# A graph-attention layer on one core: x loaded through ScalarE's queue, more product buffers, folded columns in PSUM, four late tiles, blank rows last

## The edit

The loads of x move from SyncE's queue to ScalarE's, each issued when the tile two before it has been transposed. GpSimd's products get six buffers, four of them in the third adj buffer, so that the first load of that buffer waits for their sums. The folded columns and a copy of a2 lie in a free bank of PSUM; VectorE adds up all of GpSimd's products first and then makes its own. Four tiles instead of three get late scores, with five buffers of transposed x. The searches begin a step later and run at 13 tiles in 10 steps instead of 9 in 7. W_out is loaded after ten adj tiles, and all blank rows are stored behind the last adj load.

```diff
@@ -74,8 +74,8 @@
         gather_and_finish(nc, x, stage, w_hi, w_lo, b_out, seq_d, rec_d, out, identf, N, D, NT, KT, ROW)
 
 
-LATE = 3
-TURNED = 4
+LATE = 4
+TURNED = 5
 
 
 def project_search_sort(nc, x, adj, w_seq, a1, a2, w_out, seq_d, rec_d, stage, identf, ones, powers, max_s2, ctrl,
@@ -95,7 +95,11 @@
 
     def found(p):
 
-        return min(NT, 9 * (p - LATE) // 7 + 1) if p > LATE else 0
+        return min(NT, 13 * (p - LATE) // 10 + 1) if p > LATE else 0
+
+    def late_ps(t):
+
+        return seq_ps[:, LATE % 2, t, 0:2 * HEADS] if t < 3 else seq_ps[:, 1 - LATE % 2, 2, 0:2 * HEADS]
 
     LAST = next(p for p in range(NT) if found(p + 1) == NT)
 
@@ -111,7 +115,6 @@
 
         w = stage[:, :, :]
         avec = sb("avec", [P, 2, DH], F32)
-        wa = sb("wa", [P, KT, 2, HEADS], F32)
         product = sb("product", [P, HEADS, DH], F32)
         blank = sb("blank", [P, ROW // 4], F32)
         xin = sb("xin", [P, 2, D], F32)
@@ -122,7 +125,9 @@
         adj_in = sb("adj_in", [P, ADJS, N], F32)
         number = sb("number", [P, N], F32)
         unused = sb("unused", [P, N], BF16)
-        products = unused[:, :].bitcast(F32).rearrange("p (b h d) -> p b h d", b=2, h=HEADS)
+        products = [b.rearrange("p (b h d) -> p b h d", h=HEADS, d=DH)[:, j, :, :]
+                    for b, m in ((adj_in[:, 2, :], 4), (unused[:, :].bitcast(F32), 2)) for j in range(m)]
+        RP = len(products)
         cand = sb("cand", [P, 3, 8 * QUARTERS], F32)
         seq = sb("seq", [P, 2, SEQ], F32)
         slots = sb("slots", [P, NT, SLOTS], F32)
@@ -177,6 +182,9 @@
 
         xT_ps = ps("xT_ps", [P, 2, KT // 2, P], F32)
         seq_ps = ps("seq_ps", [P, 2, 3, 512], F32)
+        bank = seq_ps[:, 1 - LATE % 2, 2, :]
+        a_own = bank[:, 0:DH].rearrange("p (o d) -> p o d", o=1)
+        wa = bank[:, DH:DH + KT * 2 * HEADS].rearrange("p (k s h) -> p k s h", k=KT, s=2)
         spare = (LAST + 2) % 2
         place_ps = seq_ps[:, spare, 0:2, 0:HC]
         count_ps = seq_ps[:, spare, 2, 0:KEYS]
@@ -188,6 +196,8 @@
         a_mul = sem("a_mul")
         a_mul_own = sem("a_mul_own")
         a_sum = sem("a_sum")
+        a_sum_own = sem("a_sum_own")
+        a_banked = sem("a_banked")
         w_high = sem("w_high")
         w_split = sem("w_split")
         wa_high = sem("wa_high")
@@ -233,9 +243,9 @@
             pool.wait_ge(a_in, 32)
             for k in range(KT):
                 pool.wait_ge(w_in[k], 16)
-                if k >= 2:
-                    pool.wait_ge(a_sum, 2 * (k - 1))
-                pool.tensor_tensor(products[:, k % 2, :, :], w[:, k, :].rearrange("p (h d) -> p h d", h=HEADS),
+                if k >= RP:
+                    pool.wait_ge(a_sum, k - RP + 1)
+                pool.tensor_tensor(products[k % RP], w[:, k, :].rearrange("p (h d) -> p h d", h=HEADS),
                                    avec[:, 1:2, :].broadcast_to([P, HEADS, DH]), ALU.mult).then_inc(a_mul, 1)
             pool.wait_ge(number_made, 2)
             for t in range(NT):
@@ -272,11 +282,6 @@
 
         @block.sync
         def _(sp):
-            def load_x(t):
-                if t >= 2:
-                    sp.wait_ge(x_turned, t - 1)
-                sp.dma_start(xin[:, t % 2, :], x[t * P:(t + 1) * P, :]).then_inc(x_in[t % 2], 16)
-
             def load_adj(t):
                 if t >= ADJS:
                     sp.wait_ge(searched, t - ADJS + 1)
@@ -285,26 +290,23 @@
 
             sp.dma_start(avec[:, 0, :], a2.partition_broadcast(P)).then_inc(a_in, 16)
             sp.dma_start(avec[:, 1, :], a1.partition_broadcast(P)).then_inc(a_in, 16)
-            load_x(0)
             for k in range(KT):
                 sp.dma_start(w[:, k, :], w_seq[k * P:(k + 1) * P, :]).then_inc(w_in[k], 16)
-            load_x(1)
-            for t in range(ADJS):
+            load_adj(0)
+            load_adj(1)
+            sp.wait_ge(a_sum, KT)
+            load_adj(2)
+            for t in range(ADJS, NT):
                 load_adj(t)
-            for p in range(2, NT):
-                load_x(p)
-                for t in range(found(p - 2) + ADJS, min(NT, found(p - 1) + ADJS)):
-                    load_adj(t)
-                if p == LAST:
+                if t == 10:
                     sp.wait_ge(w_split, KT)
-                    sp.wait_ge(a_sum, 2 * KT)
+                    sp.wait_ge(a_sum_own, KT)
                     sp.dma_start(stage[:, :, :], w_out.rearrange("(k p) d -> p k d", p=P)).then_inc(w_out_in, 16)
-                    sp.wait_ge(blank_made, 1)
-                if p >= LAST:
-                    for t in range((p - LAST) * NT // (NT - LAST), (p - LAST + 1) * NT // (NT - LAST)):
-                        sp.dma_start(seq_d[N + t * P:N + (t + 1) * P, :].rearrange("p (r c) -> p r c", r=4),
-                                     blank[:, :].rearrange("p (o c) -> p o c", o=1).broadcast_to([P, 4, ROW // 4])
-                                     ).then_inc(blank_out, 16)
+            sp.wait_ge(blank_made, 1)
+            for t in range(NT):
+                sp.dma_start(seq_d[N + t * P:N + (t + 1) * P, :].rearrange("p (r c) -> p r c", r=4),
+                             blank[:, :].rearrange("p (o c) -> p o c", o=1).broadcast_to([P, 4, ROW // 4])
+                             ).then_inc(blank_out, 16)
             sp.wait_ge(blank_out, 16 * NT)
             sp.wait_ge(w_out_in, 16)
 
@@ -336,15 +338,17 @@
                                   xT_hi[:, buf, :, :].rearrange("p (b k) i -> p b k i", b=2),
                                   ALU.subtract).then_inc(xT_copied, 1)
 
+            def add_products(k):
+                dve.wait_ge(a_mul, k + 1)
+                dve.tensor_reduce(wa[:, k, 1, :], products[k % RP], AX.X, ALU.add).then_inc(a_sum, 1)
+
             def fold(k):
                 if k:
-                    dve.wait_ge(a_sum, 2 * k)
+                    dve.wait_ge(a_sum_own, k)
                 dve.tensor_tensor(product[:, :, :], w[:, k, :].rearrange("p (h d) -> p h d", h=HEADS),
-                                  avec[:, 0:1, :].broadcast_to([P, HEADS, DH]), ALU.mult).then_inc(a_mul_own, 1)
-                dve.wait_ge(a_mul, k + 1)
-                dve.tensor_reduce(wa[:, k, 1, :], products[:, k % 2, :, :], AX.X, ALU.add).then_inc(a_sum, 1)
+                                  a_own.broadcast_to([P, HEADS, DH]), ALU.mult).then_inc(a_mul_own, 1)
                 dve.wait_ge(a_mul_own, k + 1)
-                dve.tensor_reduce(wa[:, k, 0, :], product[:, :, :], AX.X, ALU.add).then_inc(a_sum, 1)
+                dve.tensor_reduce(wa[:, k, 0, :], product[:, :, :], AX.X, ALU.add).then_inc(a_sum_own, 1)
 
             def search(t):
                 dve.wait_ge(is_numbered, t + 1)
@@ -463,15 +467,19 @@
             copy_xT(1)
             for k in range(2, KT):
                 w_low(k)
-            dve.wait_ge(a_in, 32)
+            dve.wait_ge(a_banked, 1)
+            for k in range(KT):
+                add_products(k)
+                if k == 3:
+                    copy_xT(2)
             for k in range(KT):
                 fold(k)
-                if k == 2:
-                    copy_xT(2)
+                if k == 3:
+                    copy_xT(3)
             dve.wait_ge(wa_high, 1)
-            dve.scalar_tensor_tensor(w_lo[:, :, D:SEQ], wa[:, :, :, :].rearrange("p k s h -> p k (s h)"), W_LIFT,
+            dve.scalar_tensor_tensor(w_lo[:, :, D:SEQ], wa.rearrange("p k s h -> p k (s h)"), W_LIFT,
                                      w_hi[:, :, D:SEQ], ALU.mult, ALU.subtract).then_inc(wa_split, 1)
-            for p in range(2, NT):
+            for p in range(3, NT):
                 if p + 1 < NT:
                     copy_xT(p + 1)
                 for t in range(found(p), found(p + 1)):
@@ -527,7 +535,7 @@
                     mm.then_inc(seq_done, 1)
 
             def late_scores(t):
-                out = seq_ps[:, LATE % 2, t, 0:2 * HEADS]
+                out = late_ps(t)
                 for k in range(KT):
                     pe.matmul(out, xT_hi[:, t, k, :], w_hi[:, k, D:SEQ], start=(k == 0), stop=False)
                     pe.matmul(out, xT_hi[:, t, k, :], w_lo[:, k, D:SEQ], start=False, stop=False)
@@ -574,9 +582,14 @@
                 act.wait_ge(w_in[k], 16)
                 act.activation(w_hi[:, k, 0:D], w[:, k, :], ACT.Copy, scale=W_LIFT).then_inc(w_high, 1)
 
+            def load_x(t):
+                act.dma_start(xin[:, t % 2, :], x[t * P:(t + 1) * P, :]).then_inc(x_in[t % 2], 16)
+
             def high(t):
                 buf = t % TURNED
                 act.wait_ge(x_turned, t + 1)
+                if t + 2 < NT:
+                    load_x(t + 2)
                 if t >= TURNED:
                     act.wait_ge(seq_done, t - TURNED + 1)
                 act.copy(xT_hi[:, buf, :, :].rearrange("p (b k) i -> p b k i", b=2), xT_ps[:, :, :, :]).then_inc(xT_high, 1)
@@ -607,15 +620,19 @@
 
             def evacuate_late(t):
                 act.wait_ge(late_done, t + 1)
```

(15 more changed lines are left out.)

## The program it belongs to

```python
seq = (x @ W_seq).reshape(N, H, DH)
score1 = jnp.einsum('nhd,d->hn', seq, a1)
score2 = jnp.einsum('nhd,d->hn', seq, a2)
scores = jax.nn.leaky_relu(score1[:, :, None] + score2[:, None, :], negative_slope=0.2)
scores = scores + (1.0 - adj)[None, :, :] * -65500.0
attn = jax.nn.softmax(scores, axis=-1)
hidden = jnp.einsum('hij,jhd->ihd', attn, seq).reshape(N, D_IN)
hidden = jax.nn.elu(hidden @ W_out + b_out)
out = _layernorm(x + hidden, axis=-1)
```

## The kernel as it stood

| what | value |
|---|---|
| median of 3 runs | 1272.06 us (1271.34 to 1272.66) |
| the profiled execution | 1272.39 us, span 1270.3 us |
| busy over the span | PE 84%, DVE 73%, POOL 66%, ACT 30% |
| TensorE waits for the split of the folded columns (L532 <- DVE L472) | 17.7 us, once |
| last evacuation of a projection starts (L603) | 456.33 us |
| the next stage's first load | 474.93 us |

### Its profile

How to read it: one execution, slowest core, us unless ns; L and a number is a source line. 1 busy time by engine, 2 the same in 40 slices (tenths; PEclk the granted TensorE clock), 3 DMA queues, 4 the chain that set the end, 5 groups by cost and what they waited for, 6 DMA issues and landing times.

```text
span 1270.3 us, 17640 instructions
## 1 busy us (share of the span) xinstructions
PE 1066.7 (84%) x6888; PEld 713.3 (56%) x6888; DVE 924.9 (73%) x1387; ACT 377.9 (30%) x442; POOL 843.5 (66%) x474
## 2 busy tenths in 40 slices
PE   4759999899987831981999999999999999888693
PEld 2346666666654521981566666666666666556461
DVE  4986686567755507953688888888989898988662
ACT  4045456455632111006122222222121212111122
POOL 2869998988970460005468878888888888887601
PEclk9979999999998975995999999999999999999897
DMA  8228988797899918537567888888888989888501
GB/s 365 100 93 291 333 306 289 275 347 291 305 366 296 303 69 273 159 109 229 167 218 261 265 290 273 282 273 297 274 297 288 308 277 296 292 285 269 172 33 66
DMA packets 100755, 316.93 MB, mean 249 GB/s; under 512 B 10919, under 2 KB 44711, under 8 KB 96580
## 3 DMA queue, kind: packets, MB, share of 16 engines
q0 software_dynamic: 49376, 171.59, 40.9%
q1 hardware_dynamic: 46260, 127.23, 29.5%
q10 hardware_dynamic: 5040, 17.04, 3.4%
HBM read 271.52 MB, written 51.97 MB: 255 GB/s over the span
## 4 chain that ended last, share of the span: by engine, by line
PE 28%; DVE 13%; issue 6%; ACT 2%; DMA 2%; POOL 1%; DVEq 1%; SPq 0%; POOLq 0%
PE z_ps L1213 15%; PE accT L1191 11%; DVE near L1092 7%; DVE stage L1106 2%; DVE stage L1111 2%; DMA near<-seq_scratch,rec 2%; ACT hT_hi L1242 1%; ACT near L1230 1%; PE z_ps L1207 1%; DVEq L1118 1%; DVE stats L1117 1%; POOL near L1005 1%; DMA b_two<-in_L_gnn_b_out_dram 0%; POOL out_dram L1022 0%; DVE mv L1119 0%
## 5 line engine op out<-in xcount | busy, mean ns | idle before, releaser
L1005 POOL DMA_INDIRECT near<-seq_scratch,rec x271 | 378.2, 1396 | 102.5 <-issue 71.1
L1191 PE MATMUL accT<-identf,near 128*128 128x128 f32 x2168 | 288.9, 277 | 65.5 <-DVE near L1092 64.1
L1191 PEld LDWEIGHTS accT<-identf,near 128*128 128x128 f32 x2168 | 252.4, 143 | 136.4 <-DVE near L1092 96.8
L1092 DVE TENSOR_TENSOR near<-near,weight 128x1024 f32<-128x1024 f32 x271 | 322.6, 1218 | 1.1
L243 POOL TENSOR_TENSOR adj_in<-adj_in,number 128x4096 f32<-128x4096 f32 x32 | 283.3, 8889 | 30.9 <-DMA adj_in<-in_adj_dram 30.9
L521 PE MATMUL seq_ps<-w_hi,xT_hi 128*128 128x352 f16 (+1 forms) x744 | 232.1, 321 | 0.2 <-DVE w_lo L327 0.2
L521 PE MATMUL seq_ps<-w_lo,xT_hi 128*128 128x352 f16 (+1 forms) x744 | 231.8, 320 | 0.0
L1213 PE MATMUL z_ps<-w_out_hi,hT_hi 128*128 128x512 f16 x512 | 195.8, 382 | 0.0
L1213 PE MATMUL z_ps<-w_out_lo,hT_hi 128*128 128x512 f16 x512 | 195.1, 381 | 0.0
L524 PE MATMUL seq_ps<-w_hi,xT_lo 128*128 128x352 f16 (+1 forms) x744 | 157.1, 319 | 0.0
L352 DVE MAX8 cand<-adj_in 128x8 f32<-128x1024 f32 x128 | 147.1, 1211 | 0.5
(11 more groups left out here) (182 smaller groups left out, 1115.4 us busy)
## 6 DMA issues: line engine op xcount, KB each, us to landing
adj_in<-in_adj_dram SPq DMA_DIRECT2D x32, 2048.0 KB, 9.4
seq_scratch<-blank SPq DMA_DIRECT2D x32, 520.0 KB
xin<-in_x_dram SPq DMA_DIRECT2D x32, 512.0 KB, 11.4
values<-seq_scratch SPq DMA_DIRECT2D x4, 4096.0 KB, 14.9
seq_scratch<-seq ACTq DMA_DIRECT2D x29, 520.0 KB, 7.2
near<-seq_scratch,rec POOLq DMA_INDIRECT x271, 5.9
stage<-in_L_gnn_W_seq_dram SPq DMA_DIRECT2D x8, 512.0 KB, 9.4
stage<-in_L_gnn_W_out_dram SPq DMA_DIRECT2D x1, 4096.0 KB, 23.2
```

The source lines that it names most:

```text
L1005: pool.indirect_dma_start(near[:, ring(i, s), :], None, seq_d, bass.IndirectOffsetOnAxis(ap=rec[:, TILES[i], s:s + 1].bitcast(U32), axis=0 ...
L1092: dve.tensor_tensor(rows, rows, weight[:, i % 2, s, :].rearrange("p (h o) -> p h o", o=1).broadcast_to([P, HEADS, DH]), ALU.mult).then_inc ...
L1191: mm = pe.matmul(accT[:, par, c, :], near[:, ring(i, s), c * P:(c + 1) * P], identf[:, :], start=(s == 0 and c % 4 == 0), stop=(s == COUNT ...
```

## Measured

New time over old: 0.9695, so faster.

The changed kernel takes 1231.17 us (median of 4, 1230.06 to 1235.18) where the kernel before takes 1272.36 us (median of 4): a ratio of 0.9695, 95% interval 0.9672 to 0.9719, 41.2 us less. Its profiled execution took 1235.18 us, span 1233.1 us. The next stage's first load moved from 474.93 to 435.90 us, 39.0 us earlier; what follows took 795.4 us of the span before and 797.2 after. So the whole difference is in the first stage.

The account below looks back on a forecast made before the run. TensorE was taken to pace the first stage when nothing stops it, with GpSimd and DMA close behind; 18 + 24 x 0.7 = 35 us plus about 3 for blank rows gave 1272 - 38 = 1234 us, range 1216 to 1256.

Parts of the forecast that it names:

- 18 us at the start: First stage up to turn(5): folded columns in PSUM and x on ScalarE's queue bring it to about 77 us from 95.89.
- 17 over 24 tiles: Steady tiles up to project(28), which ranking follows: 12.2 us each instead of 12.9, written as 24 x 0.7.
- 3 for the blank rows: End of the first stage: about 3 us more gained where late x loads stood behind blank rows.
- The strongest way to the slow side: Three-buffer adj chain falls behind on full DMA engines, stops TensorE through xT_lo, delays blank rows past scatters; about 1280 us.
- they move with it by 18 + 24 x 0.7: The 32 record scatters, still 42 us, follow the ranking after project(28) and so start 35 us earlier.
- pace of 12.2 us a tile: 28 tiles after turn(5): 12.2 us each against 12.9 before, TensorE alone needing about 11.7.
- the prediction's measure: Time per tile over the 28 tiles after turn(5), for the kernel before (456 - 94)/28 = 12.9 us.
- TensorE's own 11.7 us: Steady tiles: TensorE alone would need about 11.7 us per tile.
- gaps in GpSimd's supply of adj: Steady tiles: 1.3 adj tiles per projection ask 11.6 us of GpSimd without a gap; before, it waited 30.9 us for adj.
- average of 12.9 us a tile: Kernel before, 28 tiles after turn(5): (456 - 94)/28 = 12.9 us each, the base for the steady gain.

## Afterwards

### Why the prediction's number was right, and what in its account was not

The first stage by legs, each cut from the splits of x tiles 5, 27 and 28, the first scatter and the next stage's first load (us):

| kernel | to tile 5 | 5 to 27 | 27 to 28 | 28 to scatter | scatter to next stage | next stage |
|---|---|---|---|---|---|---|
| before | 95.9 | 274.2 | 23.1 | 35.0 | 46.8 | 474.9 |
| changed | 73.7 | 263.8 | 11.6 | 40.3 | 46.5 | 435.9 |
| before, with x on ScalarE's queue | 91.4 | 253.9 | 12.2 | 33.5 | 46.6 | 437.6 |
| changed, with x back on SyncE's queue | 73.7 | 278.6 | 31.3 | 40.3 | 46.6 | 470.4 |
| before, with the blank rows behind the last load of x | 96.8 | 273.2 | 11.6 | 33.5 | 53.2 | 468.3 |
| changed, with the folded columns in SBUF | 94.0 | 262.1 | 12.0 | 40.3 | 46.6 | 455.0 |
| changed, with W_out behind all of adj | 73.7 | 256.1 | 11.6 | 40.3 | 46.6 | 428.3 |
| changed, with half of GpSimd's numbering | 73.8 | 256.2 | 11.8 | 40.3 | 46.7 | 428.8 |

**The main cause** is the queue of the loads of x. With that moved alone, and the blank rows thereby last, the kernel took 1235.6 us, a ratio of 0.9696 against 0.9695 for the whole change. With everything but that, 1266.9 us (0.9949). On SyncE's queue a load of x stood behind adj loads that wait for a search, W_out and blank stores. SyncE's queue in the kernel before, in a step with two searches and around the first blank stores, and the split of tile 28, which waits for ScalarE's part of the tile and that for TensorE, which waited 11.1 us for x:

```profile
126.24 6.49 SPq L284 DMA_DIRECT2D adj_in<-in_adj_dram  x2
132.78 0.60 SPq L278 DMA_DIRECT2D xin<-in_x_dram  x1
...
352.42 25.33 SPq L305 DMA_DIRECT2D seq_scratch<-blank  x6
377.80 1.94 SPq L278 DMA_DIRECT2D xin<-in_x_dram  x1
```

```profile
393.18 1.23 DVE L335 TENSOR_TENSOR xT_lo<-xT_ps,xT_hi 128x1024 f16<-128x1024 f32 x1 [15.88 <-ACT xT_hi L582]
```

With x on ScalarE's queue the stage saves 4.5 us up to tile 5, 20.3 from 5 to 27, where TensorE had waited 17.1 us for x and showed a granted clock of 0.99 against 1.00, 10.9 between 27 and 28, where one split had waited 15.9 us, and 1.5 before the scatters. The x loads themselves hardly became faster: their median from issue to landing went from 11.4 to 9.6 us (10.0 in the changed kernel). They are issued earlier. The Trainium skill says as much under "DMA: Bandwidth & Descriptors", section "Issuing engines are not separate DMA queues": DMAs started by different engines run on the same 16 DMA engines and interleave. It adds that starting them on several engines only saves the starting engine's time. Here the measurement goes further: a start also stood behind loads that waited for a search and behind blank stores, and moving it was worth 36 us of 1272. With the blank rows alone moved behind x the kernel took 1266.4 us, so 31 of the 36 us came only with x out of the adj loads' way. Whether x needs a queue of its own for that, or only an earlier place on SyncE's, no run tells.

**The time, 1234 us, was right** (1231.2), and so was the sum up to the scatters (38 us forecast, 38.8 measured), but not its terms. Forecast were 18 us at the start, 17 over 24 tiles and 3 for the blank rows. The legs of the changed kernel gave 22.2 up to tile 5, 10.4 from 5 to 27, 11.5 between 27 and 28, and took back 5.3 before the scatters. That these add up to 38.8 is luck. The strongest way to the slow side, adj falling behind and stopping TensorE, appeared only as 5.2 us of one wait and 6.9 of another.

**The start.** The step was that folded columns in PSUM would make the two long VectorE instructions short and reach tile 5 some 18 us earlier. The 18 set the transposition of tile 5, forecast at 77 us, against its split at 95.9; the transposition stood at 91.4 us before and at 70.4 after. The split came 22.2 us earlier, also with x back on SyncE's queue, and the mechanism was as told: with the columns put back in SBUF multiplies took 9.61 and 8.46 us beside GpSimd's numbering instead of 1.2, and the kernel 1251.4 us. The Trainium skill's page "SBUF — State Buffer", section "Who interferes with whom", has the rule: VectorE with two SBUF inputs contends with a GpSimd instruction that reads SBUF, and one with at most one SBUF input, outside the two-port modes, does not. This trace agrees on both sides, with 9.61 us against 1.21; the reductions beside it stayed at 1.22 us.

**The step that failed** is the one that added this lead to the end as a term of its own: "they move with it by 18 + 24 x 0.7". The prediction had no term for two other parts of the same change that use the lead up. On top of x's own queue the rest of the change is 17.7 us ahead at tile 5 and 1.7 us ahead at the next stage. From tile 5 to 28 it gives back 9.3 us, and 7.8 of them are the early load of W_out: with W_out behind adj these tiles took 267.7 us instead of 275.5, and the kernel 1223.5 us. GpSimd waited 10.27 us behind it and could not catch up, since 1.3 tiles a step take it 11.6 us, as long as a step of TensorE. With its work halved 7.4 us came back, though W_out stayed where it was. Another 6.8 us go between tile 28 and the first scatter: 40.3 us in all five kernels with the 13-in-10 schedule that ran, 33.5 where the 9-in-7 schedule was not held up, because the last step then has two searches instead of one ahead of the numbering. One search takes 6.2 us of VectorE in the trace; that share was not run by itself. With W_out behind adj, 9.4 us of the lead of 17.7 do reach the next stage (428.3 against 437.6 us).

**The steady part.** The pace of 12.2 us a tile was right (12.14 by the prediction's measure, last evacuation included), its reason only in part. It was put down to TensorE's own 11.7 us, to gaps in GpSimd's supply of adj and to the DMA engines. TensorE's own pace was 11.64 us, and a gap of GpSimd did count, but it was one stall behind W_out. The DMA engines were not the limit: with W_out late TensorE ran at its own pace with 327 GB/s and a DMA share of 0.92, where the changed kernel had 329 and 0.91. By the prediction's measure 28 tiles took 340 us, 14 more than 28 times 11.64: 7.8 are the stall, and TensorE's wait of 6.9 us for the ranking is about the rest.

**The blank rows** were sized at about 3 us where x had stood behind them. The leg from 27 to 28 alone gave 11.5 us. The average of 12.9 us a tile hid this, since it spread one stall over 28 tiles. The blank rows' place by itself brings little of it: with that alone the kernel took 1266.4 us, 5.3 less, as they are then issued until 457.7 us, after the last scatter's start at 455.2.

So the forecast met its number by two errors that cancel: the start's gain was counted in full at the end, where all but 1.7 us of it are used up by the early W_out and the last step, and the queue's gain, 36 us alone, was put at 17 + 3 = 20.

### What to carry to other kernels

A load that waits for one chain should not stand in one queue with loads that wait for another: give it a queue of its own before anything is made faster. A lead early in a stage is not yet a gain: follow it leg by leg to the end, look there for the parts of the same change that use it up, and cut averages at the stalls. Where two engines run at the same pace, as TensorE at 11.64 us and GpSimd at 11.6 here, one large transfer ahead of either's input is a delay that is not made up for: 7.6 of 10.3 us reached the end.

### What the runs showed that was not expected

- One load of W_out (4 MB) ahead of an adj load cost 7.6 us of the stage's end when placed early, and nothing that shows when placed behind adj, with blank stores and x loads beside it.
- TensorE's waits went with a slightly lower granted clock. From 110 to 340 us it sat idle for 11.1 us in the kernel before (busy 218.88 of 230) and for none with x on ScalarE's queue, and the granted clock was 0.99 against 1.00 of full speed: 1489 matmuls against 1586, 147.0 ns of busy time each against 145.0, so by this estimate 3 us more on top of the 11.1. The changed kernel's 5.2 us of waiting in that stretch went with a clock of 0.99 too.
- Halving GpSimd's work on each adj tile, 8.89 to 4.5 us, brought 7 us and no more: TensorE was busy 100.00 us in 100 at full clock from 200 to 300 us.
- The folding in SBUF cost the changed kernel 20 us, all of it at the start: it is 20.3 us behind at tile 5 and 19.1 at the next stage.
